# Weighting gathered graph rows before or inside the selector matmul, on one Trainium2 core

## The chip, the cores and the metric

One core of one Trainium2 chip runs the whole program. The metric is the device time of one execution in microseconds (us); of several runs the median is given.

## The reference, cut to what matters

The network is a graph layer followed by a token mixer and a feed-forward block. Only the graph layer bears on this change. There are 1,250 nodes with 768 features, 41,250 directed edges (self-loops included) and 34 relations.

```python
seg  = edge_type * n + dst
agg  = segment_sum(x[src], seg, num_segments=N_REL * n)
cnt  = segment_sum(ones,   seg, num_segments=N_REL * n)
mean = agg.reshape(N_REL, n, -1) / maximum(cnt, 1.0).reshape(N_REL, n, 1)
h1   = einsum('rni,rio->no', mean, W_rel) + x @ W_root + b_rgcn
xw   = h1 @ W_gcn
deg  = segment_sum(ones, dst, num_segments=n) + 1.0
norm = rsqrt(deg)[src] * rsqrt(deg)[dst]
out  = segment_sum(xw[src] * norm[:, None], dst, num_segments=n) + xw / deg[:, None] + b_gcn
```

The kernel turns the order round: it first multiplies all node rows by each relation's matrix (y = x W_r), then sums, for each edge, row (relation, source) of y with the weight 1 / cnt[relation, destination] into the destination's row.

## The kernel before, in words

The program is a row of blocks; each engine has its own instruction stream in a block, and the blocks are separated by barriers. Four of them matter here.

**order_block** sorts nothing by moving data: VectorE works out for each edge a slot in a table, so that the edges of one tile of 125 destination nodes stand together. 128 slots are an edge block, G edge blocks a superblock (G = 2, so 256 edges); all edges of a superblock have their destinations in one node tile, and tile_of[n] says in which. Slots that no edge fills hold row 0 and a destination of -1, which no selector matches.

**relation_block** runs 36 products of the 1,250 rows (34 relations, the root matrix, the mixer's matrix) as 18 pairs. A pair is 20 node tiles; each tile is 36 TensorE matmuls of 128x384 (rows_mm: each factor is split into a high and a low part, lines 142 to 145), ScalarE copies the result to ys (L578) and SyncE stores it to y in DRAM (L549). The next matrix is loaded to raw, ScalarE makes its high part (L582), VectorE its low part (L595). Under this work the other engines prepare the edges:

- GpSimd scatters the 330 columns of edge records into the table in DRAM, 125 records at a time (L677 to L693): copy the record to rcur (L680), wait for the copy, issue the indirect DMA (L684). Two are in flight, each with a semaphore of its own. When all have landed, SyncE loads the sorted table (L562).
- From pair 8 on (COUNT_FROM), each node tile of TensorE is followed by one superblock of counting (L649): VectorE builds 0/1 rows for source node, relation and destination (L606 to L610), six matmuls add them up over 1,284 columns (1,250 sources and 34 relations), and VectorE adds the result to count (L618). Pairs 8 to 16 do this for 180 superblocks.

**gather_block** makes h1. For each edge block GpSimd copies a column of row numbers (L738), waits for the copy and issues an indirect DMA that fetches 128 rows of 3 KB (L741) into one of 8 slots. The weight of each edge is made on the way: TensorE turns the relation rows (L768), ScalarE picks the 125 nodes' inverse counts (L758) and copies the turned rows (L759), TensorE multiplies the two (L776), and VectorE masks the product with the destination (L832): a selector in fp32 with the weight in it. TensorE multiplies selector and fetched rows in fp32, four matmuls of 128x384 for a superblock of two blocks (L788), and VectorE adds the result to acc (L840). Before that VectorE waits for acc and the bias (L729, L730); the ten bias additions come at the end (L855). SyncE has only these two loads in this block.

The blocks after it (the second product, the spreading along edges from count, mixing, attention) are not touched.

Of the kernel before, what the change touches and what calls it, by code (L numbers as in the profile page):

```python
# [6 lines left out]
ALU = mybir.AluOpType  # L7
# [18 lines left out]
G = 2  # L26
SBE = EB * G
NSB = 2 * math.ceil((E // SBE + T) / 2)
NSB = 4 * math.ceil(NSB / 4)
NB = NSB * G  # L30
PAIRS, PT = NREL // 2, 2 * T
# [3 lines left out]
COUNT_FROM = PAIRS - 1 - COUNT_PAIRS  # L35
assert NSBP >= NSB + 3
# [12 lines left out]
    "table": (EB * NBP, 4),  # L49
# [37 lines left out]
def _build(nc, a, out, scr, top):  # L87
# [39 lines left out]
    prefix = sb0("prefix", [NT, NT])  # L127
# [239 lines left out]
    records = sbg("records", [EB, max(EC * 5, NBP * 4)])  # L367
    rec = records[0:NT, 0:EC * 5].rearrange("p (c f) -> p c f", f=5)
    table = records[:, 0:NBP * 4].rearrange("p (b f) -> p b f", f=4)

    count = sbg("count", [NT, T, N + R], U16)
    inv_count = sbg("inv_count", [NT, T, R])
# [9 lines left out]
    def order_block():  # L382

        with ExitStack() as ctx:
            sb = allocate(ctx)
            given = sb("given_edges", [NT, 3, EC], I32)
            edge = sb("edge", [NT, 3, EC])
# [6 lines left out]
            fill = sb("fill", [128, NBP, 4])  # L394
# [59 lines left out]
            def _(dve):  # L454
# [43 lines left out]
                link(nc.vector.scalar_tensor_tensor(rec[:, :, 4].bitcast(U32), pos[:, :], float(NBP), tmp[:, :], ALU.mult, ALU.add))  # L498
# [21 lines left out]
    def relation_block():  # L520
        with ExitStack() as ctx:  # L521
            sb = allocate(ctx)
            ys = [sb(f"ys{s}", [NT, D]) for s in range(2)]
            rcur = [sb(f"rcur{s}", [NT, 5]) for s in range(2)]
            cur = [sb(f"c_cur{s}", [EB, G, 4]) for s in range(2)]
            src = [sb(f"c_src{s}", [EB, G, N + R], F16) for s in range(2)]
            dst = [sb(f"c_dst{s}", [EB, G, NT], F16) for s in range(2)]
            deg, tmp = sb("deg", [NT, T]), sb("c_tmp", [NT, T])
            ld, hi, lo, mm, ev = (sem("rel_" + n) for n in ("loaded", "high", "low", "product", "taken"))
            yst, sct, cp = sems("y_stored", 2), sems("scattered", 2), sem("record_copied")  # L530
            tl, ch, hot, cm, fl, sq = (sem("cnt_" + n) for n in ("table_loaded", "chain", "onehot", "product", "added", "sqrt"))
# [4 lines left out]
            DEGREES = 3  # L536
            CB = (N + R) // 3
            assert 3 * CB == N + R

            @block.sync  # L540
            def _(sp):
# [12 lines left out]
                def pairs(p0, p1):  # L554
                    with sp.Fori(p0, p1) as p:
                        pair(p, lambda n: yv[bass.ds(p * PT + n, 1)].rearrange("a p d -> (a p) d"),
                             lambda s: weights[bass.ds(p * 2 + s + 2, 1)].rearrange("a p k n -> (a p) k n"))

                pairs(0, COUNT_FROM)
                for s in range(2):  # L560
                    sp.wait_ge(sct[s], 16 * (EC // 2))
                sp.dma_start(table[:, :, :], tab_rows).then_inc(tl, 16)  # L562
                pairs(COUNT_FROM, PAIRS - 2)
# [7 lines left out]
            def _(act):  # L571
                def pair(p, last):
                    for n in range(PT):
# [9 lines left out]
                        if last and n == T:  # L583
                            act.wait_ge(ch, NSBP + DEGREES)
                            nc.scalar.activation(dinv[:, :], deg[:, :], ACT.Sqrt).then_inc(sq, 1)
# [7 lines left out]
            def _(dve):  # L593
# [4 lines left out]
                link(nc.vector.memset(count[:, :, :], 0))  # L598
                with dve.Fori(0, COUNT_FROM) as p:
                    for s in range(2):  # L600
                        dve.wait_ge(hi, p * 2 + s + 1)
                        low(1 - s).then_inc(lo, 1)

                def onehots(s, c):

                    link(nc.vector.tensor_copy(cur[s][:, :, :], table[:, bass.ds(c * G, G), :]))  # L606
                    for g in range(G):
                        nc.vector.tensor_scalar(src[s][:, g, 0:N], iota16[:, :], cur[s][:, g, 1:2], None, ALU.is_equal)  # L608
                        nc.vector.tensor_scalar(dst[s][:, g, :], iota16[:, 0:NT], cur[s][:, g, 2:3], None, ALU.is_equal)
                        ins = nc.vector.tensor_scalar(src[s][:, g, N:N + R], iota16[:, 0:R], cur[s][:, g, 3:4], None, ALU.is_equal)  # L610
                    ins.then_inc(hot, 1)

                def add(c):

                    v = dve.value_load(tile_of[0:1, bass.ds(c, 1)], min_val=0, max_val=T - 1)
                    o = count[:, bass.ds(v, 1), :].rearrange("p a (b n) -> p (a b) n", b=3)
                    dve.wait_ge(cm, c + 1)
                    nc.vector.tensor_tensor(o, o, psum[0:NT, 4:7, 0:CB], ALU.add).then_inc(fl, 1)  # L618
                    dve.wait_ge(fl, c + 2)

                dve.wait_ge(tl, 16)
                onehots(0, 0)
                with dve.Fori(0, COUNT_PAIRS) as q:
                    link.enter(q, PT)
                    for n in range(PT):
                        onehots((n + 1) % 2, q * PT + n + 1)
                        add(q * PT + n)
                        if n % T == 3:
                            dve.wait_ge(hi, q * 2 + (COUNT_FROM * 2 + n // T + 1))
                            low(1 - n // T).then_inc(lo, 1)  # L630
                    link.leave(COUNT_PAIRS)

                dve.wait_ge(hi, (PAIRS - 1) * 2 + 1)
                low(1).then_inc(lo, 1)
                link(nc.vector.tensor_reduce(deg[:, :], count[:, :, N:N + R], AX.X, ALU.add))
                link(nc.vector.tensor_scalar(deg[:, :], deg[:, :], 1.0, None, ALU.add))
# [3 lines left out]
                link(nc.vector.tensor_scalar(inv_count[:, :, :], count[:, :, N:N + R], 1.0, None, ALU.max))  # L640
                link(nc.vector.reciprocal(inv_count[:, :, :], inv_count[:, :, :]))

            @block.tensor
            def _(pe):
                pe.sem_inc(mm, DONE)
                pe.sem_inc(ev, FREE)  # L646
                pe.sem_inc(fl, 1)

                def count_edges(s, c):  # L649
                    pe.wait_ge(hot, c + 1)  # L650
                    pe.wait_ge(fl, c + 1)
                    for g in range(G):
                        for i in range(3):
                            last = nc.tensor.matmul(psum[0:NT, 4 + i, 0:CB], dst[s][:, g, :], src[s][:, g, i * CB:(i + 1) * CB],  # L654
                                                    start=(g == 0), stop=(g == G - 1))
                    last.then_inc(cm, 1)

                def pair(p, c=None):
                    for n in range(PT):
# [5 lines left out]
                        if c is not None:  # L665
                            count_edges(n % 2, c * PT + n)

                pair(0)
                with pe.Fori(1, COUNT_FROM) as p:
                    pair(p)  # L670
                with pe.Fori(0, COUNT_PAIRS) as q:
                    pair(q + COUNT_FROM, q)
# [3 lines left out]
            def _(pool):  # L676
                def scatter(c, s, first):  # L677
                    if not first:
                        pool.wait_ge(sct[s], c * 16)
                    nc.gpsimd.tensor_copy(rcur[s][:, :].bitcast(U32),  # L680
                                          rec[:, bass.ds(c * 2 + s, 1), :].rearrange("p a f -> p (a f)").bitcast(U32)).then_inc(cp, 1)
                    pool.wait_ge(cp, c * 2 + s + 1)
                    pool.nop(nofuse=True)
# [997 lines left out]
```

## Time and profile before

| what | us |
|---|---|
| median of 3 runs (4544.91 to 4547.55) | 4547.38 |
| span of the profiled execution, first to last instruction | 4551.4 |
| TensorE busy in it | 3971.0 (87%) |
| VectorE, ScalarE, GpSimd busy | 1659.5, 763.3, 947.2 |
| mean granted TensorE clock | 0.935 of 2.4 GHz |

The profile is of one execution; its own time is the span, 4551.4 us, which is 4.0 us above the median of the runs. Busy shares are averages over stages with different limits, so the sections below go by stage. A wait is listed with the instruction that ended it. Starts and lengths of GpSimd's DMA instructions cover the making of the transfer's descriptors, not the transfer.

### The profile page before, as it was taken

Reading aid. Unit: us, or ns where it says so; the run is one execution under the profiler, and the core shown is the slowest. Engines: PE = TensorE matmul, PEld = TensorE weight load, DVE = VectorE, ACT = ScalarE, POOL = GpSimd, SP = SyncE. Lnnn points to the kernel's source line nnn. Section 1 sums busy time; section 2 is a strip of 40 time slices with the busy share of each in tenths; the row PEclk is TensorE's granted clock in tenths of the full one; section 3 lists DMA queues with packets and bytes.
Section 4 is the critical chain, followed back from the end, with each engine's and each line's share of the span. In section 5 each row is a group of like instructions: output and inputs, shape, how many; then the busy total and the mean of one; then the engine's idle time right before and its main releaser. Section 6 shows DMA issues by size and latency. Waiting matters only on the chain. (4 is left out here: it accounts for less than half of the span.)

```text
span 4551.4 us, 59127 instructions
## 1 busy us (share of the span) xinstructions
PE 3971.0 (87%) x21016; PEld 3531.5 (78%) x21016; DVE 1659.5 (36%) x3189; ACT 763.3 (17%) x1129; POOL 947.2 (21%) x1363
## 2 busy tenths in 40 slices
PE   3999999997399999999999969999989773889746
PEld 3999999997399999999999955454549663787635
DVE  6000000000245454545454214444443486314353
ACT  3111111111011111111111111111112110022201
POOL 1444444444300000000000025555540000000000
PEclk9999999998699999999999979999999885899967
DMA  3333333332122222222222236676751022111212
GB/s 96 101 87 103 103 102 101 86 103 86 25 89 77 93 73 92 75 93 74 93 73 95 78 110 190 197 202 198 202 173 42 3 72 80 56 39 43 58 43 92
DMA packets 147800, 432.09 MB, mean 95 GB/s; under 512 B 24274, under 2 KB 31561, under 8 KB 147679
## 3 DMA queue, kind: packets, MB, share of 16 engines
q1 hardware_dynamic: 109599, 294.27, 19.9%
q0 software_dynamic: 38080, 136.33, 11.4%
q8 instruction: 60, 0.98, 0.1%
q14 instruction: 61, 0.50, 0.0%
HBM read 275.17 MB, written 155.01 MB: 95 GB/s over the span
## 5 line engine op out<-in xcount | busy, mean ns | idle before, releaser
L142 PE MATMUL psum<-r_wh,ath 128*125 128x384 f32 x4320 | 1487.2, 344 | 3.5 <-PEq L646 3.5
L143 PE MATMUL psum<-r_wl,ath 128*125 128x384 f32 x4320 | 1459.5, 338 | 0.0
L145 PE MATMUL psum<-r_wh,atl 128*125 128x384 f32 x4320 | 1108.3, 338 | 0.0
L142 PEld LDWEIGHTS psum<-r_wh,ath 128*125 128x125 f32 x4320 | 802.4, 186 | 12.4 <-PEq L646 3.7
L143 PEld LDWEIGHTS psum<-r_wl,ath 128*125 128x125 f32 x4320 | 800.9, 185 | 0.1
L145 PEld LDWEIGHTS psum<-r_wh,atl 128*125 128x125 f32 x4320 | 780.3, 186 | 0.1
L578 ACT ACTIVATE ys<-psum 125x768 f32<-125x768 f32 x360 | 291.8, 811 | 1961.6 <-PE psum L145 1944.2
L788 PE MATMUL psum<-yg,g_sel 128*125 128x384 f32 x1376 | 524.2, 511 | 24.4 <-DMA yg<-scratch_y,row 19.8
L684 POOL DMA_INDIRECT scratch_table<-rcur x330 | 447.7, 1357 | 296.5 <-POOL rcur L680 275.2
L595 DVE TENSOR_TENSOR r_wl<-r_raw,r_wh 128x4608 fp32r<-128x4608 f32 x35 | 173.6, 4961 | 902.8 <-ACT r_wh L582 900.4
L618 DVE TENSOR_TENSOR count<-count,psum 125x1284 f32 x180 | 268.3, 1491 | 572.5 <-PE psum L654 572.5
L788 PEld LDWEIGHTS psum<-yg,g_sel 128*125 128x125 f32 x1376 | 234.8, 188 | 220.0 <-DMA yg<-scratch_y,row 104.4
L738 POOL COPY row<-records 128x1 uint32 (+1 forms) x344 | 79.8, 232 | 1496.6 <-POOLq L521 1471.7
L741 POOL DMA_INDIRECT yg<-scratch_y,row x344 | 333.1, 968 | 275.4 <-POOL row L738 223.4
L654 PE MATMUL psum<-c_src,c_dst 128*125 128x428 f16 x1080 | 226.8, 345 | 106.0 <-DVE c_src L610 106.0
L840 DVE TENSOR_TENSOR room<-room,psum 125x768 f32 x172 | 164.1, 954 | 364.2 <-PE psum L788 363.5
L654 PEld LDWEIGHTS psum<-c_src,c_dst 128*125 128x125 f16 x1080 | 146.5, 136 | 146.8 <-DVE c_src L610 106.4
L608 DVE TENSOR_SCALAR c_src<-iota,c_cur 128x1250 f16<-128x1250 f16 x362 | 197.3, 545 | 6.4
L582 ACT ACTIVATE r_wh<-r_raw 128x4608 fp32r<-128x4608 f32 x35 | 141.9, 4055 | 192.3 <-DMA r_raw<-in_L_gnn_W_rel 182.6
L758 ACT ACTIVATE g_inv<-inv_parts 34x252 fp32r x174 | 72.1, 414 | 599.3 <-PE psum L768 599.1
L680 POOL COPY rcur<-records 125x5 uint32 (+1 forms) x330 | 82.3, 250 | 374.1 <-DMA scratch_table<-rcur 289.6
L776 PE MATMUL psum<-g_inv,g_relt 34*128 34x126 f32 x696 | 116.2, 288 | 23.8 <-DVE g_sel L832 23.1
(343 smaller groups left out, 3480.0 us busy)
## 6 DMA issues: line engine op xcount, KB each, us to landing
scratch_y<-ys SPq DMA_DIRECT2D x360, 375.0 KB
r_raw<-in_L_gnn_W_rel SPq DMA_DIRECT2D x34, 2304.0 KB, 11.8
room<-scratch_y SPq DMA_DIRECT2D x2, 3750.0 KB
yg<-scratch_y,row POOLq DMA_INDIRECT x344, 4.3
scratch_table<-rcur POOLq DMA_INDIRECT x330, 5.1
xs<-in_x SPq DMA_DIRECT2D x5, 750.0 KB
room<-in_x SPq DMA_DIRECT2D x10, 375.0 KB
scratch_x<-room SPq DMA_DIRECT2D x10, 375.0 KB
```

Source lines behind the costliest of these rows:

```text
L142: nc.tensor.matmul(o, lh, rh, start=start, stop=False)
L143: nc.tensor.matmul(o, lh, rl, start=False, stop=False)
L145: last = nc.tensor.matmul(o, ll, rh, start=False, stop=stop)
L578: nc.scalar.activation(halves(ys[n % 2][:, :]), wide(n % 2), ACT.Copy).then_inc(ev, 1)
L595: return nc.vector.tensor_tensor(wl[s][:, :, :], raw[:, :, :], wh[s][:, :, :].bitcast(F32), ALU.subtract)
L608: nc.vector.tensor_scalar(src[s][:, g, 0:N], iota16[:, :], cur[s][:, g, 1:2], None, ALU.is_equal)
L618: nc.vector.tensor_tensor(o, o, psum[0:NT, 4:7, 0:CB], ALU.add).then_inc(fl, 1)
L654: last = nc.tensor.matmul(psum[0:NT, 4 + i, 0:CB], dst[s][:, g, :], src[s][:, g, i * CB:(i + 1) * CB], start=(g == 0), stop=(g == G - 1))
L684: pool.indirect_dma_start(out=tab, out_offset=bass.IndirectOffsetOnAxis(rcur[s][:, 4:5].bitcast(U32), 0), in_=rcur[s][:, 0:4], in_offset=N ...
L741: pool.indirect_dma_start(out=yg[s][:, :], out_offset=None, in_=y, in_offset=bass.IndirectOffsetOnAxis(row[s][:, :], 0)).then_inc(gl[s], 16)
L788: last = nc.tensor.matmul(psum[0:NT, 2 * s + h, 0:HALF], sel[q][:, g, :], yg[slot][:, h * HALF:(h + 1) * HALF], start=(g == 0), stop=(g == ...
L840: nc.vector.tensor_tensor(o, o, wide(s), ALU.add).then_inc(fl, 1)
```

## The change

- Superblocks have 512 edges (G = 4): 90 of them, 360 edge blocks (before 172 and 344). A table record gets a fifth field, dst * 34 + relation.
- GpSimd's loops are written out as straight code, and its copies ahead of the indirect DMAs are gone: the DMA takes its column of numbers straight from the record or the table. Four scatters may be in flight. GpSimd itself then loads the table.
- Counting is in two passes: relations alone in pairs 4 to 8 (four matmuls of 34 columns for a superblock), then sources in pairs 9 to 13 (twelve matmuls of 416 to 418 columns, one-hot rows of 1,250 in a ring of four). Pairs 14 to 16 are plain.
- After the first pass VectorE makes the inverse counts; GpSimd stores them to DRAM and fetches each edge's weight from there, 360 indirect DMAs of 128 single numbers, during the rest of relation_block.
- In gather_block there are 12 slots. ScalarE scales a fetched block by its weights into a high part (yh), VectorE makes the low part (yl) from the block, the weight and yh, the selector is 0/1, and TensorE runs four matmuls for each block on the split parts. The relation turns and the weight products are gone. The bias is added first.

```diff
-G = 2
+G = 4
-COUNT_FROM = PAIRS - 1 - COUNT_PAIRS
+REL_FROM = 4
+ADJ_FROM = REL_FROM + COUNT_PAIRS
+PLAIN_FROM = ADJ_FROM + COUNT_PAIRS
...
+                    for n in range(PT):
+                        rel_onehots((n + 1) % 2, q * PT + n + 1)
+                        rel_add(n % 2, q * PT + n)
+                        if n % T == 3:
+                            following_low(q + REL_FROM, n // T)
...
+                        c = q * PT + n
+                        adj_onehots(n % 2, c)
+                        for g in range(G):
+                            adj_block(n, c, g)
+                        adj_add(c)
                         if n % T == 3:
+                            following_low(q + ADJ_FROM, n // T)
...
+                for c in range(EC):
+                    if c >= 4:
+                        pool.wait_ge(sct[c % 4], 16 * (c // 4))
+                    pool.indirect_dma_start(out=tab, out_offset=bass.IndirectOffsetOnAxis(rec[:, c, FIELDS:FIELDS + 1].bitcast(U32), 0),
+                                            in_=rec[:, c, 0:FIELDS], in_offset=None).then_inc(sct[c % 4], 16)
...
+                pool.dma_start(table[:, :, :], tab_rows).then_inc(tl, 16)
+                pool.wait_ge(tl, 16)
+                pool.wait_ge(inv_made, 2)
+                pool.dma_start(scr["inverse"].rearrange("(t p r) a -> p t (r a)", p=NT, r=R), inv_count[:, :, :]).then_inc(inv_stored, 16)
+                pool.wait_ge(inv_stored, 16)
+                for b in range(NB):
+                    if b >= 4:
+                        pool.wait_ge(wgt[b % 4], 16 * (b // 4))
+                    pool.indirect_dma_start(out=weight[:, b:b + 1], out_offset=None, in_=scr["inverse"],
+                                            in_offset=bass.IndirectOffsetOnAxis(table[:, b, 4:5].bitcast(U32), 0)).then_inc(wgt[b % 4], 16)
...
             def _(pool):
+                for b in range(NB):
+                    if b >= SL:
+                        pool.wait_ge(lo, b - SL + 1)
+                    pool.indirect_dma_start(out=yg[b % SL][:, :], out_offset=None, in_=y,
+                                            in_offset=bass.IndirectOffsetOnAxis(table[:, b, 0:1].bitcast(U32), 0)).then_inc(gl[b % SL], 16)
...
             def _(act):
+                for b in range(NB):
+                    if b >= RING and b % G == 0:
+                        act.wait_ge(mm, b // G - 1)
+                    act.wait_ge(gl[b % SL], 16 * (b // SL + 1))
+                    nc.scalar.activation(yh[b % RING][:, :], yg[b % SL][:, :], ACT.Copy, scale=weight[:, b:b + 1]).then_inc(hi, 1)
...
+                def rest(b):
+                    if b >= RING and b % G == 0:
+                        dve.wait_ge(mm, b // G - 1)
+                    dve.wait_ge(hi, b + 1)
+                    nc.vector.scalar_tensor_tensor(yl[b % RING][:, :], yg[b % SL][:, :], weight[:, b:b + 1],
+                                                   yh[b % RING][:, :].bitcast(F32), ALU.mult, ALU.subtract).then_inc(lo, 1)
...
+                select(0)
+                select(1)
+                for b in range(G):
+                    rest(b)
                 dve.wait_ge(ld, 32)
+                for t in range(T):
+                    ins = nc.vector.tensor_tensor(acc[:, t, :], acc[:, t, :], bias[:, :], ALU.add)
+                ins.then_inc(fl, 1)
+                for n in range(NSB):
+                    for g in range(G if n + 1 < NSB else 0):
+                        rest((n + 1) * G + g)
+                    add(n)
+                    if n + 2 < NSB:
+                        select(n + 2)
```

## Rows read from the trace of the kernel before

**Rows 1.** Stage windows: PE, PEld, DVE, ACT, POOL busy; PEclk, DMA share, GB/s

```profile
88.00:596.00 508.00, 508.00 (x2887) 507.95 (x2888) 45.12 (x9) 96.72 (x88) 232.74 (x286) 1.00 0.34 98
...
1104.00:1211.00 107.00, 2.60 (x15) 2.27 (x14) 0.20 (x2) 4.85 (x2) 58.77 (x83) 0.53 0.14 33
1211.00:2676.00 1465.00, 1456.48 (x8244) 1407.05 (x8244) 686.09 (x1475) 232.51 (x218) 0.10 (x1) 1.00 0.25 82
2676.00:2728.00 52.00, 15.14 (x54) 9.06 (x54) 18.25 (x21) 4.09 (x12) 26.92 (x24) 0.60 0.54 172
2728.00:3396.00 668.00, 642.06 (x2378) 338.63 (x2378) 282.74 (x688) 114.57 (x336) 385.87 (x664) 1.00 0.68 195
```

**Rows 2.** Waits: engine, line, waited for: us in total, times, longest

```profile
PE psum L654 <- DVE c_src L610: 106.0, 1, 106.0
PEld psum L788 <- DMA yg<-scratch_y,row: 104.4, 143, 3.0
...
DVE c_cur L606 <- issue: 47.9, 8, 6.2
...
DVE g_cur L829 <- DMA g_bias<-in_L_gnn_b_rgcn: 31.1, 1, 31.1
```

**Rows 3.** Timeline of GpSimd in the scatter: start, length, what, [idle before]

```profile
128.18 0.19 POOL L680 COPY rcur<-records 125x5 uint32 x1 [1.73 <-DMA scratch_table<-rcur]
...
134.50 0.19 POOL L680 COPY rcur<-records 125x5 uint32 x1 [1.77 <-DMA scratch_table<-rcur]
...
1175.64 1.20 POOL L684 DMA_INDIRECT scratch_table<-rcur  x1 [0.87 <-POOL rcur L680]
1176.84 0.20 POOL L680 COPY rcur<-records 125x5 uint32 x1
1177.91 1.20 POOL L684 DMA_INDIRECT scratch_table<-rcur  x1 [0.87 <-POOL rcur L680]
```

**Rows 4.** Timeline of VectorE, two additions of the counting stage

```profile
1231.71 1.49 DVE L618 TENSOR_TENSOR count<-count,psum 125x1284 f32 x1 [3.97 <-PE psum L654]
...
1239.13 1.49 DVE L618 TENSOR_TENSOR count<-count,psum 125x1284 f32 x1 [3.95 <-PE psum L654]
```

**Rows 5.** Groups by line and shape: busy us, mean ns, idle before

```profile
L741 POOL DMA_INDIRECT yg<-scratch_y,row x344 | 333.1, 968 | 275.4 <-POOL row L738 223.4 <-PE psum L788 52.1
...
L618 DVE TENSOR_TENSOR count<-count,psum 125x1284 f32 x180 | 268.3, 1491 | 572.5 <-PE psum L654 572.5
...
L608 DVE TENSOR_SCALAR c_src<-iota,c_cur 128x1250 f16<-128x1250 f16 x362 | 197.3, 545 | 6.4
...
L1421 PE MATMUL psum<-room,probst 125*94 125x64 f32 x480 | 46.6, 256 | 1.3 <-ACT probst L1460 1.3
...
L1126 DVE SCALAR_TENSOR_TENSOR room<-room,ln_1mv,ln_1gain 125x768 f32<-125x768 f32 x10 | 10.2, 1019 | 0.4
```

**Rows 6.** Two lines' instructions: ns least/median/most, first and last start

```profile
L935 ACT ACTIVATE p_xh<-room x9: 834/839/845, 3487.9 to 3493.8; 125x768 fp32r<-125x768 f32 x9
...
L498 DVE SCALAR_TENSOR_TENSOR records<-pos,tmp x1: 746/746/746, 42.2 to 42.2; 125x330 uint32<-125x330 f32 x1
```

**Rows 7.** Timelines of VectorE and GpSimd at three places, by time

```profile
170.60 4.96 DVE L595 TENSOR_TENSOR r_wl<-r_raw,r_wh 128x4608 fp32r<-128x4608 f32 x1 [64.11 <-ACT r_wh L582]
...
170.77 5.86 POOL L684 DMA_INDIRECT scratch_table<-rcur  x1 [0.87 <-POOL rcur L680]
...
296.74 1.21 POOL L684 DMA_INDIRECT scratch_table<-rcur  x1 [0.87 <-DMA scratch_table<-rcur]
...
296.86 4.96 DVE L595 TENSOR_TENSOR r_wl<-r_raw,r_wh 128x4608 fp32r<-128x4608 f32 x1 [58.64 <-ACT r_wh L582]
...
2681.53 13.44 DVE L823 TENSOR_TENSOR g_rel<-records,iota 128x1530 f16<-128x1530 f32 x8
...
2681.90 13.25 POOL L738 COPY row<-records 128x1 uint32<-128x1 uint32 x1
```

**Rows 8.** Timeline of VectorE, the ten bias additions

```profile
3395.84 8.77 DVE L855 TENSOR_TENSOR room<-room,g_bias 125x768 f32<-125x768 f32 x10
```

More of the change, by code:

```diff
@@ L366, in _build @@
     tile_of = sbg("tile_of", [1, NSBP], I32)
[L367 to L372, printed above, removed]
+    records = sbg("records", [EB, max(EC * (FIELDS + 1), NBP * FIELDS)])
+    rec = records[0:NT, 0:EC * (FIELDS + 1)].rearrange("p (c f) -> p c f", f=FIELDS + 1)
+    table = records[:, 0:NBP * FIELDS].rearrange("p (b f) -> p b f", f=FIELDS)
+    count = sbg("count", [NT, T, N], U16)
+    weight = sbg("edge_weight", [EB, NB])
     xform = ExitStack()
@@ L552, in pair @@
                             sp.dma_start(raw[:, :, :], following(s)).then_inc(ld, 16)
[L554 to L563, printed above, removed]
+                with sp.Fori(0, PAIRS - 2) as p:
+                    pair(p, lambda n: yv[bass.ds(p * PT + n, 1)].rearrange("a p d -> (a p) d"),
+                         lambda s: weights[bass.ds(p * 2 + s + 2, 1)].rearrange("a p k n -> (a p) k n"))
                 pair(PAIRS - 2, lambda n: yv[(PAIRS - 2) * PT + n],
@@ new lines, in _, with field, spread_iota @@
+                nc.vector.memset(count[:, :, :], 0).then_inc(afl, 1)
+                nc.vector.memset(rel_count[:, :, :], 0.0).then_inc(rfl, 1)
+                with dve.Fori(0, REL_FROM) as p:
+                    for s in range(2):
+                        following_low(p, s)
+                def field(c, f, n):
+                    return table[:, bass.ds(c * G, G), f:f + 1].broadcast_to([EB, G, n])
+                def spread_iota(n):
+                    return iota16[:, 0:n].unsqueeze(1).broadcast_to([EB, G, n])
@@ L704, in gather_block @@
             sb = allocate(ctx)
[L705 to L706 removed]
+            SL = 12
+            RING = 2 * G
             yg = [sb(f"yg{s}", [EB, D]) for s in range(SL)]
[L708 to L712 removed]
@@ L719, in gather_block @@
-            cp, ld, ch, hot, ip, trn, rt, vv, sl, mm, fl = (sem("gat_" + n) for n in (
-                "row_copied", "loaded", "chain", "onehot", "inverse_parts", "transposed", "relation_rows", "weights",
-                "selector", "product", "added"))
+            ld, hi, lo, sl, mm, fl = (sem("gat_" + n) for n in ("loaded", "high", "low", "selector", "product", "added"))
             block = ctx.enter_context(nc.Block())
-            LAST = NSB + 2
-            cuts = [min(NBP, round(NBP * i / PIECES)) for i in range(PIECES + 1)]
@@ L772, in weights @@
[L772 to L786 removed]
+                        b = n * G + g
@@ L787, in sums @@
+                        pe.wait_ge(lo, b + 1)
                         for h in range(2):
-                            last = nc.tensor.matmul(psum[0:NT, 2 * s + h, 0:HALF], sel[q][:, g, :], yg[slot][:, h * HALF:(h + 1) * HALF],
-                                                    start=(g == 0), stop=(g == G - 1))
+                            for part in (yh, yl):
+                                last = nc.tensor.matmul(psum[0:NT, 2 * (n % 4) + h, 0:HALF], sel[n % 2][:, g, :],
+                                                        part[b % RING][:, h * HALF:(h + 1) * HALF],
+                                                        start=(g == 0 and part is yh), stop=(g == G - 1 and part is yl))
```

286 lines of the change are left out of this document (108 added, 178 removed).

## The prediction

> **What bounds the kernel now.** I read the windows by stage first, because each stage has another limit, then the waits, then the timelines of GpSimd and VectorE where the change touches them.
>
> In relation_block TensorE is the limit. From 88 us on it is busy all the time at full clock until 1106.6 us: the window from 1104 to 1211 us shows 2.60 us of work [rows 1]. By then it has done 8 pairs and one tile, 161 tiles: (1106.6 - 88) / 161 = 6.33 us a tile, 126.5 us a pair. Then it waits 106.0 us for the first one-hot rows of the count [rows 2]. The reader is to see why: GpSimd was still scattering records, 58.77 us of work in that same window [rows 1]. With the table there, one superblock takes 1239.13 - 1231.71 = 7.42 us [rows 4], so its six count matmuls cost 1.09 us, 0.18 us each, and 180 of them 196 us. TensorE is again nearly full (1456 of 1465 us) [rows 1].
>
> In gather_block TensorE is busy 642 of 668 us [rows 1], but 104.4 us of idle time of its weight loads end with a fetched block [rows 2]. GpSimd sets that pace: 664 copies and issues in 668 us, that is 332 pairs at about 2.0 us [rows 1]. An issue alone is 0.97 us [rows 5]. The first 52 us pass before acc and bias have landed (VectorE waits for the bias at the end) [rows 1, 2], the last 9 us are the ten bias additions [rows 8].
>
> The sum is made against the profiled span of 4551.4 us, of which relation_block takes 2676 - 88 = 2588 us and gather_block 3405 - 2676 = 729 us; 4 us come off at the end, since the span is 4.0 us above the median.
>
> **Order of edges.** One more operation over 330 columns, 0.75 us [rows 6], and a fifth field in the table's fill: I take +1 us. Bounds 0 and 3.
>
> **The scatter, and when counting may begin.** Counting moves from pair 8 to pair 4. TensorE asks for the first one-hots after 81 tiles, at 88 + 81 x 6.33 = 601 us. VectorE's next low part and with it everything else stands behind this wait, so a late table stops TensorE at once, as it does now.
>
> How fast is the scatter? With two in flight and TensorE running, a round of two takes 134.50 - 128.18 = 6.32 us, and GpSimd waits for a landing in it [rows 3]. Of that, 1.21 us is the issue, 0.2 the copy, 0.87 the time from copy to issue, so landing takes about 4 us more. When TensorE stands still nothing is waited for, and a scatter comes every 1177.91 - 1175.64 = 2.27 us [rows 3]. With four in flight and no copy a round is 1.21 + 3.9 + 0.1 + 0.87 = 6.1 us for four, 1.52 us each. The lower bound is the bare issue, 1.21 us; the upper one is 2.08 us, if the 0.87 us belongs to every issue. I take 1.52 us: the copy at 1176.84 starts the moment the issue of 1175.64, 1.20 us long, ends [rows 3], so GpSimd makes its next instruction ready during an issue.
>
> Low parts stop GpSimd too: an issue that began 0.17 us after a low part took 5.86 us instead of 1.21, one that began 0.12 us before it took 1.21 as usual [rows 7]. Eight of them fall before pair 4; at 3 us each that is 25 us. The table's load and the first one-hots take 12 us. So the table is ready at 88.7 + 330 x 1.52 + 25 + 12 = 627 us: a wait of 27 us. Bounds: 0, and 88.7 + 686 + 25 + 12 - 601 = 211 us.
>
> **Counting.** Gone: the wait of 106 us and 196 us of count matmuls, 302 us. New:
> - 400 relation matmuls of 34 columns. The nearest row, 64 columns, has 46.6 / 480 = 0.097 us [rows 5]: 39 us. Bounds 6 us (34 of 428 columns at the present price) and 72 us (0.18 us each).
> - 1,200 source matmuls of 417 columns at 0.18 x 417 / 428 = 0.177 us: 212 us.
> - VectorE now makes the one-hots of a superblock after it has added the one before, so TensorE's tile of 6.33 us is all the cover. Addition 1.7 us (1.49 us now, in two parts), copy and destinations 1.0, first source row 0.55 [rows 5]: covered. With a low part of 4.96 us [rows 7] between, the first row is ready at 8.2 us, 1.9 us late, ten times; and at each turn of VectorE's loop, where it idles 47.9 / 8 = 6.0 us [rows 2], some 2.8 us, five times: 33 us. Bounds 0 and 60.
>
> Together 39 + 212 + 33 + 27 = 311 us against 302: relation_block gets 9 us longer. The wait for the table shrinks by 79 us only, because its deadline moves ahead with the counting, and what that frees goes into more counting work.
>
> **Weights.** 360 more indirect DMAs start after pair 8, near 1275 us, and must end by about 2680 us. At 1.5 us each they take 540 us, under 1,400 us of TensorE's work; even two per superblock of counting would leave them inside. I cost them at nothing; without that cover they would be 540 us.
>
> **The gather.** Per superblock of four blocks, from rows:
> - VectorE: four low parts like L1126, 1.019 us long [rows 5] and, as consecutive additions of 0.95 us start 0.88 us apart [rows 8], about 0.95 us apart; the addition to acc 0.87 and 0.29 for the tile number; the selector of 500 elements 0.60 (13.44 us for eight of 1,530 [rows 7]). 5.55 us.
> - DMA: now 0.68 of the engines' time for 336 blocks in 668 us [rows 1], 1.35 us a block, 5.4 us.
> - ScalarE 4 x 0.84 = 3.4 us [rows 6]; TensorE 16 x 0.177 = 2.8 us, or 5.7 us at the lower of its two clocks; GpSimd 4 x 0.97 = 3.9 us [rows 5].
>
> So VectorE becomes the bound, with the DMA close behind. But its low parts and its selector read two SBUF tensors, and at 2681.53 us the reader sees what this does: eight such operations in a row held up a GpSimd copy for 13.25 us, until the last had ended [rows 7]. GpSimd gets nothing in the seams. An issue needs its turn only at its very start (the issue at 296.74 us). The addition reads one SBUF tensor, and 1.16 us with the tile number lets two issues begin; the other two need pauses of VectorE. I take 0.3 us for each, 6.2 us a superblock, nearer to the end where all overlaps, because whenever VectorE runs out of blocks it pauses and GpSimd catches up with 12 slots to fill. Bounds 5.55 us, and 8.3 us if nothing overlaps (4 x 0.97 + four low parts and a selector, 4.4).
>
> The Trainium skill, "Advanced Engine Details and Errata", GPSIMD Details, states the rule: the Pool engine shares a read and a write interface with VectorE and conflicts with VectorE instructions that have two SBUF inputs. By that rule, the trace agrees: 13.25 us for a copy that takes 0.2 us. The page gives no price.
>
> gather_block: 52 us until acc and bias have landed (all of it is still waited for), 9 us of bias additions, 90 x 6.2 = 558 us, less 4 us for the first four low parts, which are done under the load, and 3 us at the end: 618 us, 111 us less than 729.
>
> **Sum.** 4551.4 + 1 + 9 - 111 = 4450 us of span, 4446 us as a median.
>
> **The rivals.**
> - *All overlaps.* The table is in time (wait 0: relation_block -18 us) and GpSimd finds its turns: 90 x 5.55 gives 560 us, -169. 4551 + 1 - 18 - 169 - 4 = 4361 us. For it: the paces of DMA and ScalarE, 5.4 and 3.4 us, would leave VectorE at its own. Against: nothing in the trace shows GpSimd getting between such operations.
> - *GpSimd is locked out (slower).* At 8.3 us a superblock the gather takes 807 us, +78: 4635 us. It decides from 7.3 us a superblock on, where (719 - 60) / 90 eats the gain. For it: the 13.25 us. Against: issues run on while VectorE works, once begun. The page's rule, taken by itself, says this.
> - *The 0.87 us belongs to the issue, not to the copy (slower).* The loops written out then save only the copy: the scatter at 2.08 us keeps TensorE waiting 211 us, the gather is 360 x (1.84 + 0.3 of port) = 770 us, +47. 4551 + 1 + 193 + 47 - 4 = 4788 us. Against: GpSimd's immediate start of a copy after an issue. The Trainium skill, "Advanced Engine Details and Errata", Sequencer Loop, says that other engine instructions can be read and queued meanwhile; no run here has yet two issues in a row to show it.
>
> **How the numbers follow.** The forecast case 0.48 (its own range 4395 to 4510), all overlaps 0.24, lock-out 0.10, costly issue 0.18. The number is that of the forecast, 4446 us. The range reaches from the first rival to the second, 4355 to 4640 us, and leaves out the third. A difference under 0.2% (9 us) can't be told from none. Forecast and first rival are faster, less 1 in 100; a lock-out near 7.3 us gives most of 0.03 for the same; the rest is slower: 0.71, 0.03, 0.26.
>
> **What would show it.** TensorE's wait at the first relation count, near 601 us, should be about 27 us (0: all in time; 200: the issue is dear). Scatters should start 1.2 us apart between waits. In the source count TensorE should wait about 1.9 us after a low part. In the gather VectorE should be busy some 90% with low parts 1.0 us long, GpSimd's issues stretched beyond 0.97 us, and additions 6.2 us apart. The prediction fails if issues never start back to back, or if blocks arrive so seldom that VectorE waits for ScalarE most of the time.

## The result and the profile after

The changed kernel takes 4471.2 us (median of four runs, 4469.4 to 4472.3) beside 4546.7 us for the kernel before: ratio 0.983, 95% interval 0.982 to 0.985. Forecast were 4446 us, range 4355 to 4640. The profiled execution has a span of 4469.0 us, 82.4 less than before; the medians differ by 75.5 us, because the profiled span before lies 4.7 us above that median and the one after 2.2 us below its own. It falls into two stages that move against each other: relation_block ends at 2710.8 us, 35 us later than before, and gather_block takes 613 us for 729.

**Relation_block.** The waits of TensorE, as in [rows 2]:

```profile
PE psum L695 <- DVE src_hot L619: 61.7, 1, 61.7
...
PE psum L705 <- DVE src_hot L652: 23.5, 14, 2.0
```

The 106.0 us wait is now 61.7 us; it begins at 605.2 us, where the relation count begins. GpSimd's scatter, by its line (shortest, median and longest issue in ns, first and last start), and the end of it on the timeline, which stands against [rows 3]:

```profile
L735 POOL DMA_INDIRECT scratch_table<-records x330: 1172/1178/5769, 88.4 to 657.6; - x165
its engine sat idle before it (us, times) until:
  issue: 165.0, 264
  DMA scratch_table<-records: 68.8, 66
...
DMA to landing us min/median/max: 2.4/4.4/11.0
```

```profile
654.60 1.18 POOL L735 DMA_INDIRECT scratch_table<-records  x1 [0.30 <-issue]
656.08 1.18 POOL L735 DMA_INDIRECT scratch_table<-records  x1 [0.30 <-issue]
657.57 1.18 POOL L735 DMA_INDIRECT scratch_table<-records  x1 [0.30 <-issue]
660.74 0.61 POOL L739 DMA_DIRECT2D records<-scratch_table  x1 [1.99 <-issue]
...
665.95 0.68 DVE L618 TENSOR_TENSOR dst_hot<-records,iota 128x500 f16<-128x500 f32 x1 [107.57 <-DMA records<-scratch_table]
```

Two issues in a row start 1.48 us apart: 1.18 us of issue and 0.30 us between them, where copy and issue had needed 2.27. A landing is the arrival of a transfer's data; GpSimd waits for the one four scatters back. The 571 us of the scatter (88.4 to 658.7) are 330 x 1.18 = 389 of issues, some 80 of those gaps (the rest of the 165 is the time before the first), 69 of landings waited for, and 421 - 389 = 32 by which issues were stretched. All of these 32 us lie in eight issues: each began 0.2 to 1.3 us after one of the eight low parts and took 4.7 to 5.8 us, to about 1 us past the end of the low part.

In the source count additions come 8.4 us apart, and 10.45 us apart across a low part (VectorE's timeline, as [rows 4] for before):

```profile
1349.61 1.02 DVE L661 TENSOR_TENSOR count<-count,psum 125x832 f32 x1 [4.00 <-PE psum L705]
...
1358.05 1.02 DVE L661 TENSOR_TENSOR count<-count,psum 125x832 f32 x1 [3.87 <-PE psum L705]
1358.99 0.58 DVE L662 TENSOR_TENSOR count<-count,psum 125x418 f32 x1
1359.49 4.95 DVE L596 TENSOR_TENSOR r_wl<-r_raw,r_wh 128x4608 fp32r<-128x4608 f32 x1
...
1368.50 1.02 DVE L661 TENSOR_TENSOR count<-count,psum 125x832 f32 x1 [1.06 <-PE psum L705]
```

**Gather_block.** Windows before and during its sums (columns as in [rows 1]), and its lines in the second window:

```profile
2711.00:2778.00 67.00, 6.54 (x16) 4.53 (x16) 14.02 (x17) 11.21 (x12) 16.90 (x16) 0.50 0.52 157
2778.00:3323.00 545.00, 370.67 (x1424) 278.58 (x1424) 474.44 (x534) 324.77 (x348) 430.16 (x344) 0.88 0.81 249
2751.00:2770.00 19.00, 0.00 (x0) 0.00 (x0) 0.85 (x1) 0.00 (x0) 0.00 (x0) 0.50 0.29 114
```

```profile
L783 POOL DMA_INDIRECT yg<-scratch_y,records x344 | 430.2, 1250 | 150.7 <-DVE yg_low L823 91.6 <-issue 59.1
L823 DVE SCALAR_TENSOR_TENSOR yg_low<-yg,edge_weight,yg_high 128x768 fp32r<-128x768 f32 x356 | 352.6, 1015 | 69.5 <-ACT yg_high L792 66.9
```

Ninety superblocks in 545 us are 6.1 us each. VectorE is busy 87% of that, but no longer the engine without slack: GpSimd's 344 issues of 1.25 us and their gaps of 0.30 make 533 of the 545 us. Where both run without a pause, the timeline shows how they meet:

```profile
2782.77 1.15 POOL L783 DMA_INDIRECT yg<-scratch_y,records  x1 [0.30 <-issue]
2784.22 1.55 POOL L783 DMA_INDIRECT yg<-scratch_y,records  x1 [0.30 <-DVE yg_low L823]
2786.08 1.56 POOL L783 DMA_INDIRECT yg<-scratch_y,records  x1 [0.30 <-DVE yg_low L823]
2787.94 1.14 POOL L783 DMA_INDIRECT yg<-scratch_y,records  x1 [0.30 <-issue]
...
2781.57 0.94 DVE L831 TENSOR_TENSOR room<-room,psum 125x768 f32 x1
2782.43 0.67 DVE L815 TENSOR_TENSOR g_sel<-records,iota 128x500 fp32r<-128x500 f32 x1
2783.02 3.79 DVE L823 SCALAR_TENSOR_TENSOR yg_low<-yg,edge_weight,yg_high 128x768 fp32r<-128x768 f32 x4
2786.74 0.94 DVE L831 TENSOR_TENSOR room<-room,psum 125x768 f32 x1
```

Here VectorE takes 5.17 us a superblock, without idle time. GpSimd starts three issues in that time, not four and not one: the two that begin under the four low parts take 1.55 us, where the block's early issues, before the first low part, take 0.94. From start to start they lie 1.86 us apart, which is two low parts. A low part begins every 0.93 us (3.79 us for four), so from these lines the seams, where one VectorE instruction follows another, can be placed: the issue of 2784.22 ends 0.89 us after the seam of 2784.88, that of 2786.08 ends 0.90 us after the seam of 2786.74. An issue thus seems to stand until the next seam and then to need 0.9 us. So GpSimd falls one block behind in each such superblock and VectorE runs out of blocks; on average both settle at 6.1 us.

### The profile page after: what moved, and what is told of

Same layout as the page of the kernel before. It is cut to its first block and busy times, and to the rows that moved or that the text cites. A ratio compares the mean times of both kernels' runs of the same rounds, so it can differ in the third digit from the quotient of the medians.

```text
span 4469.0 us, 53108 instructions
## 1 busy us (share of the span) xinstructions
PE 3740.4 (84%) x20544; PEld 3505.5 (78%) x20544; DVE 1779.6 (40%) x2678; ACT 980.4 (22%) x1140; POOL 1263.0 (28%) x1067
## 5 line engine op out<-in xcount | busy, mean ns | idle before, releaser
L783 POOL DMA_INDIRECT yg<-scratch_y,records x360 | 447.1, 1242 | 973.7 <-POOLq L525 818.5
L805 PE MATMUL psum<-yg_high,g_sel 128*125 128x384 f32 x720 | 307.3, 427 | 241.7 <-DVE yg_low L823 240.0
L735 POOL DMA_INDIRECT scratch_table<-records x330 | 421.4, 1277 | 233.8 <-issue 165.0
L747 POOL DMA_INDIRECT edge_weight<-scratch_inverse,records x360 | 387.6, 1077 | 175.0 <-issue 91.9
L792 ACT ACTIVATE yg_high<-yg,edge_weight 128x768 fp32r<-128x768 f32 x360 | 336.0, 936 | 279.7 <-DMA yg<-scratch_y,records 234.6
L823 DVE SCALAR_TENSOR_TENSOR yg_low<-yg,edge_weight,yg_high 128x768 fp32r<-128x768 f32 x360 | 356.7, 1015 | 83.0 <-ACT yg_high L792 80.4
L805 PE MATMUL psum<-yg_low,g_sel 128*125 128x384 f32 x720 | 276.1, 383 | 0.0
L705 PE MATMUL psum<-src_hot,dst_hot 128*125 128x416 f16 (+1 forms) x1200 | 230.4, 342 | 23.5 <-DVE src_hot L652 23.5
L705 PEld LDWEIGHTS psum<-src_hot,dst_hot 128*125 128x125 f16 x1200 | 162.2, 137 | 73.0 <-DVE src_hot L652 29.6
L652 DVE TENSOR_SCALAR src_hot<-iota,c_cur 128x1250 f16<-128x1250 f16 x400 | 200.9, 567 | 0.0
L742 POOL DMA_DIRECT2D scratch_inverse<-inv_count x1 | 2.1, 2111 | 666.9 <-DVE inv_count L641 666.9
```

What stands on the lines that cost most here:

```text
L652: nc.vector.tensor_scalar(src_hot[ring][:, :], iota16[:, :], cur[n % 2][:, g, 1:2], None, ALU.is_equal).then_inc(shot, 1)
L705: last = nc.tensor.matmul(psum[0:NT, 4 + i, 0:cn], dst_hot[n % 2][:, g, :], src_hot[(n * G + g) % RING][:, c0:c0 + cn], start=(g == 0), st ...
L735: pool.indirect_dma_start(out=tab, out_offset=bass.IndirectOffsetOnAxis(rec[:, c, FIELDS:FIELDS + 1].bitcast(U32), 0), in_=rec[:, c, 0:FIE ...
L747: pool.indirect_dma_start(out=weight[:, b:b + 1], out_offset=None, in_=scr["inverse"], in_offset=bass.IndirectOffsetOnAxis(table[:, b, 4:5 ...
L783: pool.indirect_dma_start(out=yg[b % SL][:, :], out_offset=None, in_=y, in_offset=bass.IndirectOffsetOnAxis(table[:, b, 0:1].bitcast(U32), ...
L792: nc.scalar.activation(yh[b % RING][:, :], yg[b % SL][:, :], ACT.Copy, scale=weight[:, b:b + 1]).then_inc(hi, 1)
```

## The experiments

The kernel before took 4546 to 4550 us beside each group of runs, so times are compared directly; differences are to the changed kernel's 4471 us unless said otherwise.

**Later counting.** `REL_FROM = 4` becomes 5.

> Counting begins one pair later (REL_FROM 5 for 4); everything else of the changed kernel stays. Theory: TensorE's 61.7 us at the first relation count is only a missed date. The table is in SBUF at about 666 us whatever TensorE does, and 20 tiles of about 6.35 us move the question for it from 604 to 731 us, so the wait goes to 0 and the time falls by about 60 us, to 4409 us. Rival: the scatter slows down when TensorE keeps running (landings take longer, more low parts lock it out), so that the table comes near 731 us too: under 15 us gained, 4456 us or more. The weights' gather moves 127 us later and stays hidden under both.

4410.3 us (ratio to before 0.969, interval 0.967 to 0.971): 61 us gained. No wait at the relation count is left in the trace, and the scatter keeps its pace (1293 ns an issue for 1277). The wait was a missed deadline: the table lands when it lands, and the count now asks later.

**Eight scatters in flight for four.**

```diff
-                    if c >= 4:
-                        pool.wait_ge(sct[c % 4], 16 * (c // 4))
+                    if c >= 8:
+                        pool.wait_ge(sct[c % 8], 16 * (c // 8))
...
```

> The changed kernel with eight scatters in flight for four; counting still begins at pair 4. In the changed kernel 68.8 us of the scatter are waits for landings, the rest is 1.18 us an issue and 0.30 us between two of them. Theory: with eight in flight a landing of 4 to 11 us is covered by 12 us of issues, the waits vanish, the table is ready near 600 us and TensorE's wait of 61.7 us falls to 0 to 10: 4410 to 4420 us. Rival: landings are slow because the transfers themselves queue up, then the waits stay and the time too: 4465 us or more.

4423.8 us, 47 gained, 4 less than the least that the theory gave. GpSimd's line no longer names a landing (all idle time is "issue", the 84 us before the first included); TensorE's wait for the table is left at 17.8 us:

```profile
L735 POOL DMA_INDIRECT scratch_table<-records x330 | 420.7, 1275 | 184.6 <-issue 184.6
...
PE psum L695 <- DVE src_hot L619: 17.8, 1, 17.8
```

The last scatter starts at 607.8 instead of 657.6 us; VectorE waits 63.4 us for the table instead of 107.6. So four in flight had been too few. The issue pace alone, 88 + 330 x 1.48 = 576 us, would meet the deadline of 605 us; the 32 us that the low parts add to eight issues, and some 11 us for the last landing, the table's load and the first one-hots, make it 620.

**No low parts, and low parts with one operand in PSUM.** The first leaves the low parts and their matmuls out. The second keeps them at their size but gives them zeros in PSUM as second operand, so the subtraction of the high part is left out:

```diff
-nc.vector.scalar_tensor_tensor(yl..., yg..., weight..., yh[b % RING][:, :].bitcast(F32), ALU.mult, ALU.subtract)
+nc.vector.scalar_tensor_tensor(yl..., yg..., weight..., psum[:, 6:8, 0:HALF], ALU.mult, ALU.subtract)
```

> The low parts of the gathered rows are left out (and their matmuls), so the sum keeps only the rounded high parts. Theory: in the gather GpSimd's issues set the pace, and what stretches them from 0.94 to 1.25 us is VectorE's low part with its two SBUF inputs. Without it an issue is 0.95 us, the pitch 1.25 us, a superblock 5.0 to 5.2 us for 6.1 (the DMA's own 5.1 is close behind): 80 to 95 us less, about 4385 us. Rival 1, the rows' transfers set the pace: 6.1 us stay, 4471 us. Rival 2, VectorE's time itself (87% busy) sets it: the pace falls too, but then the next run keeps 6.1 us.

> The low part keeps its size and its place, but its second operand is a PSUM bank (zeros) instead of the high part in SBUF, so the subtraction is left out; the products have three PSUM buffers for four. VectorE works as long as before (1.0 us each), with one SBUF input. Theory (two SBUF inputs lock GpSimd out): issues back to 0.95 us, a superblock at VectorE's own 5.2 to 5.4 us: 60 to 80 us less, about 4400 us. Rival (VectorE's or ScalarE's time, or the transfers, set the 6.1 us): issues may shorten, but the time stays within 15 us of 4471.

4386.4 us (-85) and 4384.9 us (-86). GpSimd's line in the sums of the one, then GpSimd's and VectorE's lines of the other, with two of its additions:

```profile
L783 POOL DMA_INDIRECT yg<-scratch_y,records x332 | 328.7, 990 | 144.9 <-issue 85.3 <-ACT yg_high L792 59.6
```

```profile
L784 POOL DMA_INDIRECT yg<-scratch_y,records x344 | 336.8, 979 | 154.9 <-DVE yg_low L824 81.8 <-issue 73.1
...
L824 DVE SCALAR_TENSOR_TENSOR yg_low<-yg,edge_weight,psum 128x768 fp32r<-128x768 f32 x356 | 348.7, 1143 | 0.0
...
2781.87 0.95 DVE L833 TENSOR_TENSOR room<-room,psum 125x768 f32 x1
...
2787.02 0.96 DVE L833 TENSOR_TENSOR room<-room,psum 125x768 f32 x1
```

The second run decides: VectorE does as many low parts of no less length and never idles before one now (0.0), and yet every superblock takes 5.15 us for 6.1, because an issue takes 0.98 us for 1.25. It was not VectorE's time but its second SBUF operand that cost 86 us. The Trainium skill, "Advanced Engine Details and Errata", GPSIMD Details, says that the Pool engine (GpSimd) conflicts with VectorE instructions that have two SBUF inputs. By that rule, this pair agrees. The price measured here is 0.27 us on a mean issue, 0.6 us on one that begins under them.

**The scatter written out alone, and both loops alone, in the kernel before.** Everything else of the change is left out.

> The kernel before with one part of the change: the scatter written out, without the copy, four in flight. Counting, gather and superblocks stay as they were. Theory: the scatter then ends at about 660 us as in the changed kernel, long before the count asks for the table at 1106 us; TensorE's 106 us wait goes, and nothing else moves: 4547 - 106 = 4441 us, less than the whole change gives. Rival: with a table in time the work that followed the wait runs into another one (VectorE's one-hots, TensorE's clock without its rest): 40 us or less gained.

> The kernel before with only the GpSimd loops written out, in the scatter (as in the run before, -93 us there) and in the gather; counting, superblocks of 256 edges and the selector made from the transposed one-hots stay. Theory: TensorE was already busy 642 of the 668 us of that gather, so GpSimd's faster issues (1.25 us for some 2.0 each) can give back at most those 26 us: 4430 to 4457 us. What the whole change gains in the gather then comes from the work that the early weights take from TensorE. Rival: GpSimd's pace was the true limit of the old gather, its 104 us of waits for blocks go too: 4380 us or less.

The scatter alone gives 4457.1 us, 93 less than the 4549.7 of before beside it; 10.4 of the 106 us of TensorE's wait remain, since SyncE loads the table only when the count is due:

```profile
PE psum L653 <- DVE c_src L609: 10.4, 1, 10.4
```

Both loops give 4402.6 us, 147 less than before, so the gather's loop is worth 54 us, twice what the theory allowed. It held TensorE's busy share for a limit. The window of the gather's sums:

```profile
2640.00:3253.00 613.00, 605.42 (x2368) 346.40 (x2366) 289.21 (x685) 114.64 (x336) 314.66 (x332) 1.00 0.72 213
```

The same matmuls as in [rows 1] (2368 records for 2378) now make 605 busy us for 642, at the same clock: a late block had also stretched the "busy" time. Two runs of eight matmuls, before and with the loops alone, show it; in the first a weight load waits 0.62 us for its block:

```profile
2904.23 3.11 PE L788 MATMUL psum<-yg,g_sel 128*125 128x384 f32 x8
...
2905.78 0.94 PEld L788 LDWEIGHTS psum<-yg,g_sel 128*125 128x125 f32 x4 [0.62 <-DMA yg<-scratch_y,row]
...
2906.06 2.85 PE L767 MATMUL psum<-yg,g_sel 128*125 128x384 f32 x8
```

The 104 us of weight loads that waited for blocks [rows 2] had been the better sign.

**The weighted selector.** The weights scale the 0/1 rows instead of the fetched rows; matmuls in fp32, as before the change; no high and low parts.

```diff
-nc.vector.tensor_tensor(sel..., table[...2:3]..., iota16..., ALU.is_equal)
+for g in range(G):
+    nc.vector.tensor_scalar(sel[n % 2][:, g, :], iota16[:, 0:NT], table[:, b, 2:3], weight[:, b:b + 1], ALU.is_equal, ALU.mult)
...
```

> The changed kernel, but the weights scale the selector in place of the rows: VectorE makes each block's selector as (destination equals column) times weight, 125 wide, in full fp32, and TensorE multiplies it with the fetched rows as they are, as it did before the change (0.38 us a matmul there, so 3.0 us a superblock). No scaling, no low part, 16 slots freed by the matmuls. Theory: the rows' low parts alone kept GpSimd from its 1.24 us pace; without them a superblock takes 4.96 us and all other engines fit under it: 100 us less than 6.1 us times 90, about 4380 us. Rival: the fp32 matmuls or the transfers (5.1 us by their share of the engines' time) set a new pace of 5.4 to 5.7 us: 4415 to 4440 us.

4396.2 us (-75). The window of its sums:

```profile
2790.00:3238.00 448.00, 448.00 (x1386) 260.48 (x1385) 170.72 (x433) 0.00 (x0) 317.73 (x336) 1.00 0.88 296
```

Issues are back at 0.95 us. The cost that the theory put on TensorE was wrong: each fp32 matmul stands in the trace as two records of 0.32 us (448 us for 1386), so a superblock costs TensorE 16 x 0.32 = 5.17 us, and TensorE is the limit, busy 448 of 448 us, with GpSimd's 4.96 just under it. That is the rival's kind of limit, at 5.17 us instead of the 5.4 to 5.7 it named. The start has not become better: TensorE waits 53 us until acc has landed and has its bias (48 us in the changed kernel), and the first addition comes at 2786.8 us for 2781.6.

**The load of acc in two parts** of 112 and 13 partitions.

> Only the load of acc (3.84 MB to 125 partitions, 58 us after the start of the gather before VectorE has it) is split in two by partitions, 112 and 13. Theory: one load over 125 partitions is spread over few DMA engines, which is why 58 us pass while the DMA is half idle; split, it lands within 25 to 30 us and the additions of the first superblock begin some 30 us earlier. As GpSimd's issues set the pace and 12 slots are filled while acc is awaited, the time falls by 20 to 35 us: 4436 to 4450 us. Rival: the load is slow because the gathers' transfers share the engines with it; the split then changes nothing, 4465 us or more.

4457.5 us (4450.3 to 4462.3), 14 less than the changed kernel, under the forecast 20; the interval of its ratio (0.978 to 0.982) touches that of the changed kernel. In the trace acc has landed 43 us after the block's start, not 58, nor 25 to 30 (VectorE's timeline, then a window with the columns of [rows 1]):

```profile
2706.56 1.27 DVE L817 TENSOR_TENSOR g_sel<-records,iota 128x500 fp32r<-128x500 f32 x2 [61.65 <-PEq L525]
...
2749.33 8.78 DVE L841 TENSOR_TENSOR room<-room,g_bias 125x768 f32<-125x768 f32 x10 [23.24 <-DMA room<-scratch_y]
...
2724.00:2740.00 16.00, 3.29 (x8) 2.26 (x8) 1.02 (x1) 6.55 (x7) 3.63 (x4) 0.50 1.03 259
```

Each theory had half. In the changed kernel, once the fetches have stopped, the load alone keeps 0.29 of 16 engines busy, 4.6 of them (window from 2751 us above). The Trainium skill, "DMA: Bandwidth & Descriptors", section "Why a DMA increments its semaphore by 16 and not by 1", says that a transfer runs on the largest number of engines up to 16 that divides the outermost dimension of both of its sides; for 125 partitions that is 5, and the trace agrees. Split, the load and the fetches together fill all engines (1.03), so the load now shares them with the fetches: the rival's half.

**The low part before the addition** in the source count.

```diff
-                        adj_add(c)
                         if n % T == 3:
                             following_low(q + ADJ_FROM, n // T)
+                        adj_add(c)
```

> The changed kernel with one line moved: in the source count VectorE's low part of the next weights stands before the addition of that superblock, not behind it. Theory: TensorE's 53 us of waits for source one-hots come ten times from that low part (2.0 us late each) and from VectorE's loop turns. Before the addition, VectorE has idle time: its one-hots are ready some 3 us before TensorE has counted the superblock, so the low part delays the addition by about 1.7 us, and 13.4 us after the addition before, the next first row is still 1.3 us ahead of TensorE. The ten delays go: 17 to 20 us less, 4451 to 4454 us. Rival: the late addition makes TensorE wait for its PSUM banks instead, nothing gained: 4465 us or more.

4455.6 us (ratio 0.980, interval 0.979 to 0.981): 16 gained, a little under the forecast. TensorE's waits for source rows fall from 14 to 4:

```profile
PE psum L705 <- DVE src_hot L652: 6.2, 4, 2.0
```

What remains are VectorE's loop turns. The 53 us of the theory add TensorE's 23.5 us of waiting matmuls and 29.6 us of waiting weight loads, which overlap in time. The additions give the size: ten come 2.0 us late after a low part and four 1.9 to 4.6 us late at a loop turn, 32 us in all.

**Sums from zeros.** On top of the weighted selector the root rows go to a buffer of their own, get the bias there, and are added at the end.

> The kernel with the weighted selector (4396 us), but sums begin from zeros: the root rows are loaded into a buffer of their own, get the bias while the sums run, and are added to acc at the end (ten additions, 8.8 us, which stood at the start before); four selectors for two. Theory: the 67 us in which VectorE waits for the load of acc are a stall of the whole chain, because slots and PSUM fill after four superblocks; without it the first addition comes some 15 us after the block begins, 90 superblocks at 5.17 us follow: about 40 us less, 4355 us. Rival: the load then takes its share of the DMA engines from the fetches, or TensorE starts at its lower clock: half of it comes back, 4371 us or more.

4371.9 us, 24 less than the weighted selector alone: the rival. The first addition comes 18 us after the block begins (78 in the weighted selector), but while the root rows load, the first twelve superblocks take 5.8 to 8.7 us each, 27 us more than twelve at 5.16.

**The gains in one kernel**, and the same with the root rows loaded later. Eight scatters in flight and the split load are not in it: the later count and the zero start take their place.

```diff
-sp.dma_start(root[:, :, :], tiled(y[R * N:(R + 1) * N, :])).then_inc(ld, 16)
+for t in range(T):
+    sp.wait_ge(mm, 8 + 6 * t)
+    sp.dma_start(root[:, t, :], y[R * N + t * NT:R * N + (t + 1) * NT, :]).then_inc(ld, 16)
...
```

> All that helped in one kernel: counting from pair 5, the low part before the addition, the weighted selector, sums from zeros. Theory: the gains lie in separate stages and add up: from the 4355 us expected of the zero start, 61 us for the table's wait and 18 us for the low part come off: 4276 us. Rival: the weights' gather or the source count, both a pair later, reach into the last pairs or the gather, and 20 us or more of it is lost: 4296 us or more.

> The kernel with all that helped (4288.7 us), but the root rows are loaded in ten loads of one tile each, every six superblocks from the eighth on, in place of one load at the block's start. Theory: in that kernel the first six superblocks take 6.3 to 8.7 us for 5.16, together some 15 us, because the root load shares the DMA engines with the fetches; spread out it fits into the 0.11 of the engines' time that is free, and TensorE holds 5.16 us from the first superblocks on: 12 to 18 us less, 4271 to 4277 us. Rival: the slow start is TensorE's lower clock and the empty slots, or each later load makes a stall of its own: within 5 us of 4289.

4288.7 us for the first: 83 less than the zero start, where 61 and 16 had been measured apart. 4255.1 us for the second (ratio to before 0.935, interval 0.934 to 0.937), 34 less, twice what was expected. VectorE's first additions of the first, then of the second:

```profile
2642.53 0.95 DVE L815 TENSOR_TENSOR room<-room,psum 125x768 f32 x1 [5.83 <-PE psum L794]
...
2651.36 0.95 DVE L815 TENSOR_TENSOR room<-room,psum 125x768 f32 x1 [6.85 <-PE psum L794]
...
2659.95 0.95 DVE L815 TENSOR_TENSOR room<-room,psum 125x768 f32 x1 [6.62 <-PE psum L794]
...
2668.32 0.95 DVE L815 TENSOR_TENSOR room<-room,psum 125x768 f32 x1 [6.39 <-PE psum L794]
```

```profile
2636.09 0.95 DVE L817 TENSOR_TENSOR room<-room,psum 125x768 f32 x1 [1.69 <-PE psum L796]
...
2641.24 0.95 DVE L817 TENSOR_TENSOR room<-room,psum 125x768 f32 x1 [3.18 <-PE psum L796]
...
2646.40 0.95 DVE L817 TENSOR_TENSOR room<-room,psum 125x768 f32 x1 [3.18 <-PE psum L796]
```

The slow start was the load: without it the superblocks take 5.16 us from the first. It was not TensorE's clock, which is granted in full (1.00) from 2645 us on in the first kernel too, while its superblocks stay slow until some 2730 us. The theory had counted six slow superblocks and 15 us; there are twelve, and 27 us. Of the ten later loads only the first shows, in two superblocks of 5.30 and 6.25 us. The sums' span from first to last addition falls from 486 to 460 us; another 4 us lie before the first, and the block begins 2 us sooner.

## Why the prediction was right, and where it was not

The direction and the case were right, and the sum was 19 us short (4450 against 4469 of span). By medians it is 25 us: the 4 us taken off for the profile did not come back. By its terms, from the trace after:

- **When the table is ready** failed: 666 us, not 627. The step that failed is the 1.52 us for a scatter. A scatter took (571 - 32) / 330 = 1.63 us, because four in flight do not cover landings of up to 11.0 us; the term took every landing at about 4 us. That is 36 us, and the eight-in-flight run took those waits out. The bare pace was read wrong too: starts lie 1.48 us apart between waits, not 1.2. Low parts cost 32 us for 25, load and one-hots 8 for 12. TensorE waited 62 us, not 27, and that +35 is the whole of relation_block's error and more.
- **Relation matmuls**: the 99 counts from 666.9 to 1323.6 us leave 0.31 us each beside the tiles' 6.33, 31 us for the forecast 39. **Source count**: 242 us beside its 100 tiles (to 2198.4 us), against 212 + 33 = 245; the row came 2.0 us late after a low part, against 1.9, and the delays at low parts and loop turns are 32 us for the forecast 33. The run with the low part first showed that those delays are real and where they come from.
- **Weights**: hidden, from 1339 to 1888 us.
- **The gather**: 6.1 us a superblock for 6.2, 613 us for 618. The size was right, the picture half so, and the agreement is in part luck: the 0.3 us for each of two pauses was a guess, and single superblocks take from 5.17 to 8.4 us. That VectorE's two-operand work holds up GpSimd is shown by the PSUM run. "GpSimd gets nothing in the seams" is wrong: it got one start for every two low parts, in seams with a semaphore. And VectorE was named as the bound at 5.55 us; alone it needs 5.15 to 5.17, and the engine without slack is GpSimd. Its term, 4 x 0.97 = 3.9 us, left out the 0.30 us between issues and the stretching; measured it is 4 x 1.55 = 6.2.
- **Rivals.** "The 0.87 us belongs to the issue" fell: 0.30 us remain between two issues. (Its +47 us should be +41 by its own terms, 770 - 729.) "Locked out" at 8.3 us fell on the seams. "All overlaps" would have needed what the PSUM run has: 5.15 us.

**Where the gain went.** The two loops written out are worth 147 us by themselves, the whole change 76. In the version with the loops alone the gather begins 95 us sooner than before and takes 55 us less; in the whole change it begins 35 us later and takes 116 less. So the rest of the change buys 61 us in the gather and costs 130 in relation_block: 62 for the table, needed 500 us sooner, and some 67 for counting twice (31 + 242 us for 196 and the remaining 10). The 61 us belong to the early weights, the 0/1 selector with its split matmuls, the larger superblocks and the 12 slots together; no run takes them apart from the kernel before. The prediction saw that the earlier date eats most of the gain of the faster scatter; it did not set it against the loops alone.

## What to carry to other kernels

When a part is sped up, do not move the deadline that it serves forward by the same amount; time the faster part alone first. Before work is given to VectorE beside a GpSimd that issues DMAs, count its instructions with two SBUF operands, and look for a form that scales a small operand (a selector of 125 columns) instead of the rows. A load that is not needed until the end should not start together with fetches that set the pace.

## What the runs showed of the hardware

- Two indirect DMA issues of GpSimd in a row lie 0.30 us apart in all versions, with or without a wait on a semaphore that is already met between them: 1.18 us an issue for a scatter of 125 records and 0.94 for a fetch make paces of 1.48 and 1.24 us.
- An issue that begins under a chain of two-operand VectorE instructions of 0.93 us with semaphores takes 1.55 us and ends 0.9 us after a seam, as if it got its start there; with the second operand in PSUM an issue takes 0.98 us on average. Under one low part of 4.96 us, eight of eight scatter issues took 4.7 to 5.8 us for 1.18. Before the change, eight two-operand VectorE instructions in a row held a GpSimd copy for 13.25 us [rows 7]. Whether the seams' semaphores make that difference was not tried.
- TensorE's busy time of equal matmuls fell from 642 to 605 us once blocks came in time, at granted clock 1.00 in both.
